# Reset gate of a gated recurrence on fp32 matmuls of the full state, in place of fp16 parts

**Profile.** One profiled execution on the slowest core, in us unless ns is written; L12 is line 12 of the kernel. 1 busy time (PEld: TensorE's weight loads), 2 busy tenths in 40 slices (PEclk: granted clock), 3 DMA queues, 4 the chain that ended last, 5 costly groups with the idle time before them and its releaser, 6 DMA issues.

```text
span 982.7 us, 57487 instructions
## 1 busy us (share of the span) xinstructions
PE 936.0 (95%) x23634; PEld 887.9 (90%) x23634; DVE 480.5 (49%) x2206; ACT 386.0 (39%) x2122; POOL 234.1 (24%) x1046
## 2 busy tenths in 40 slices
PE   4999999999999999999999999999999999999998
PEld 4999999999999999999999999999999999999998
DVE  5444444444444444444444444444444444444444
ACT  3333333343333333433433333334434333343333
POOL 3222222222222222222222222222222222222222
PEclk9555555555555555555555555555555555555555
DMA  2000000000000000000000000000000000000000
GB/s 84 3 11 11 11 11 7 4 11 11 11 11 0 11 11 11 11 7 4 11 11 11 11 0 11 11 11 11 6 5 11 11 11 11 0 11 11 11 5 5
DMA packets 10232, 10.28 MB, mean 10 GB/s; under 512 B 1264, under 2 KB 9712, under 8 KB 10224
## 3 DMA queue, kind: packets, MB, share of 16 engines
q1 hardware_dynamic: 9936, 10.10, 3.3%
q10 hardware_dynamic: 288, 0.07, 0.0%
HBM read 5.97 MB, written 4.19 MB: 10 GB/s over the span
## 4 chain that ended last, share of the span: by engine, by line
PE 81%; DVE 7%; ACT 7%; issue 4%; DMA 1%; SPq 0%; POOL 0%; ACTq 0%; POOLq 0%
PE bank_r L466 23%; PE bank_c L431 20%; PE bank_c L466 17%; PE bank_z L466 16%; DVE halves L377 7%; ACT bank_mix L289 5%; PE bank_z L431 2%; PE bank_r L431 2%; ACT bank_mix L282 2%; DMA wi<-w_input 1%; ACT ws L260 0%; DVE wi L358 0%; SPq L176 0%; ACT xsplit L248 0%; ACT wi L265 0%
## 5 line engine op out<-in xcount | busy, mean ns | idle before, releaser
L466 PE MATMUL bank_r<-halves,ws 128*128 128x8 f16 x6144 | 335.5, 172 | 31.0 <-DVE halves L377 0.2
L466 PEld LDWEIGHTS bank_r<-halves,ws 128*128 128x128 f16 x6144 | 257.8, 108 | 78.6 <-DVE halves L377 71.5
L466 PE MATMUL bank_c<-halves,ws 128*128 128x8 f16 x6144 | 314.6, 174 | 0.0
L466 PE MATMUL bank_z<-halves,ws 128*128 128x8 f16 x6144 | 308.5, 168 | 0.0
L233 POOL TENSOR_TENSOR unscaled<-carry,shrink 128x16 f32<-128x16 f32 x512 | 114.0, 223 | 643.8 <-DVE carry L379 643.8
L372 DVE TENSOR_TENSOR_SCAN bank_memory<-reset_row,bank_c 128x32 f32<-128x32 f32 x512 | 117.1, 229 | 288.0 <-ACT reset_row L278 288.0
L466 PEld LDWEIGHTS bank_z<-halves,ws 128*128 128x128 f16 x6144 | 243.0, 104 | 0.0
L466 PEld LDWEIGHTS bank_c<-halves,ws 128*128 128x128 f16 x6144 | 242.9, 104 | 0.0
L431 PE MATMUL bank_c<-xsplit,wi 128*128 128x64 bf16 x1560 | 210.7, 336 | 3.3 <-DVE wi L358 3.3
L293 ACT ACTIVATE carry<-carry 128x16 f32<-128x16 f32 x512 | 116.1, 227 | 241.0 <-DVE carry L379 241.0
L377 DVE TENSOR_TENSOR_SCAN halves<-bank_mix,carry 128x48 f16<-128x48 f32 x512 | 131.6, 257 | 152.3 <-ACT bank_mix L289 152.3
(11 more groups left out here) (63 smaller groups left out, 220.2 us busy)
## 6 DMA issues: line engine op xcount, KB each, us to landing
X<-x SPq DMA_DIRECT2D x33, 128.0 KB, 2.1
y<-X SPq DMA_DIRECT2D x32, 128.0 KB, 1.7
ws<-w_state SPq DMA_DIRECT2D x2, 384.0 KB, 3.7
wi<-w_input SPq DMA_DIRECT2D x2, 384.0 KB, 5.9
bias<-bias ACTq DMA_DIRECT2D x1, 64.0 KB, 4.2
h_sb<-h ACTq DMA_DIRECT2D x1, 8.0 KB, 3.5
```

The costliest lines, as they stand in the source:

```text
L466: last = nc.tensor.matmul(step_sums(gate, par, sg, o), weights(ws, part, kc, gate, o), half_columns(half, q, kc), start=False, stop=True, ...
```

**Timings so far.**

| what | value |
|---|---|
| median of 3 runs | 983.74 us (983.7 to 984.06) |
| profiled execution, its own time | 984.93 us |
| span of the profile | 982.7 us |
| TensorE matmul (PE) busy | 936.0 us, 95% of the span |
| TensorE weight load (PEld) busy | 887.9 us, 90% |
| VectorE (DVE), ScalarE (ACT), GpSimd (POOL) busy | 480.5, 386.0, 234.1 us |
| mean granted TensorE clock | 0.512 of full speed |
| chain that ended last | PE 81%; DVE 7%; ACT 7%; issue 4% |

**Task.**

```python
def step(h, x_t):
    fused = jax.nn.sigmoid(jnp.concatenate([x_t, h], axis=-1) @ w_W + w_b)
    hidden_state, output_state = jnp.split(fused, 2, axis=-1)
    memory_state = x_t @ wx_W + wx_b + hidden_state * (h @ wh_W + wh_b)
    h_new = output_state * h + (1.0 - output_state) * jnp.tanh(memory_state)
    return (h_new, h_new)
_, hs = jax.lax.scan(step, h0, xT)      # 512 steps
return x + jnp.swapaxes(hs, 0, 1)       # x: (8, 512, 256), h0: (8, 256), fp32
```

**Patch.** The first fp16 part of the reset gate's weights, and the low one, are no longer made; the scaled weights are kept as an fp32 tile instead. In each step the reset gate's twelve fp16 matmuls become four fp32 matmuls, which read the full state and wait for it (`carry_ready`) and no longer for its low half. The order of products in a step changes as well: C's first four now lead, R follows, then the rest of C, and all of Z comes last.

```diff
+        reset_weights = sb("reset_weights", [P, KC, KC * P], fp32)
...
             for kc in range(KC):
-                nc.scalar.activation(ws[:, 0, kc, :], ws32[:, kc, :], ACT.Copy, scale=weight_unit
+                nc.scalar.activation(reset_weights[:, kc, :], ws32[:, kc, 0:KC * P], ACT.Copy, scale=weight_unit
+                                     ).then_inc(scaled_weights, 1)
+                nc.scalar.activation(ws[:, 0, kc, KC * P:], ws32[:, kc, KC * P:], ACT.Copy, scale=weight_unit
                                      ).then_inc(high_weights, 1)
...
-                nc.vector.scalar_tensor_tensor(ws[:, 1, kc, :], ws32[:, kc, :], weight_unit, ws[:, 0, kc, :],
-                                               ALU.mult, ALU.subtract).then_inc(low_weights, 1)
+                nc.vector.scalar_tensor_tensor(ws[:, 1, kc, KC * P:], ws32[:, kc, KC * P:], weight_unit,
+                                               ws[:, 0, kc, KC * P:], ALU.mult, ALU.subtract).then_inc(low_weights, 1)
...
+                    def reset_products():
+                        for o in range(KC):
+                            for kc in range(KC):
+                                last = nc.tensor.matmul(step_sums(R, par, sg, o), reset_weights[:, kc, o * P:(o + 1) * P],
+                                                        half_columns(state, q, kc), start=False, stop=True,
+                                                        skip_group_check=True)
+                        return last
+
                     pe.wait_ge(high_ready, t + (s + 1))
-                    state_products(R, 1, high)
-                    state_products(R, 0, high)
                     state_products(C, 1, high)
+                    pe.wait_ge(carry_ready, t + (s + 1))
+                    reset_products().then_inc(reset_summed, 1)
+                    state_products(C, 0, high)
+                    pe.wait_ge(low_ready, t + (s + 1))
+                    state_products(C, 0, low).then_inc(memory_operands, 1)
                     state_products(Z, 1, high)
-                    pe.wait_ge(low_ready, t + (s + 1))
-                    state_products(R, 0, low).then_inc(reset_summed, 1)
-                    state_products(C, 0, high)
-                    state_products(C, 0, low).then_inc(memory_operands, 1)
                     state_products(Z, 0, high)
                     state_products(Z, 0, low).then_inc(update_summed, 1)
```

More of the change, by code:

```diff
@@ L110, in gated_recurrence @@
         pick_scaled = sem("pick_scaled")
+        scaled_weights = sem("scaled_weights")
         high_weights, low_weights = sem("high_weights"), sem("low_weights")
@@ L450, in _ @@
                     issue(product)
+            pe.wait_ge(scaled_weights, KC)
             pe.wait_ge(low_weights, KC)
```

**Outcome.** New time over old: 1.695, so slower.

| | before | after |
|---|---|---|
| median | 983.74 us | 1667.8 us (1667.67 to 1667.97, 3 runs) |
| ratio | | 1.695 [1.692, 1.699] |
| span of the profile | 982.7 us | 1665.9 us |
| mean granted TensorE clock | 0.512 | 0.506 |

The change makes the kernel slower by 684 us, 1.34 us in each of the 512 steps. The prediction was 1240 us, with a range of 1020 to 1340.

What follows compares the result with a forecast made beforehand. The prediction took TensorE to bound the kernel, by its full stream or the chain through the reset gate. Reset sums 0.45 us later plus 0.05 for moved Z matmuls gave 0.50 x 512 = 256 us, 1240 us in all, range 1020 to 1340.

Steps and rivals of the forecast that it cites:

- a delay of the reset sums delays every step: In TensorE's stream and the step's chain: what delays the reset sums delays everything, so their 0.45 us counts in each step.
- the chain through the reset gate: In steps where TensorE idles 0.28 us, this chain was claimed to set the step.
- The price of four fp32 matmuls, 0.85 us: In the reset sums: the disputed term, shown by no row; four fp32 matmuls at 213 ns each.
- The forecast's 0.45 us: In each step: the reset sums end at 1.05 us, 0.45 us later than before the change.
- The start of the reset sums at 0.2 us: In each step: reset sums can start once the full state is written, at about 0.2 us, counting a wake-up.
- 0.05 us a step for the moved Z matmuls: Four Z matmuls moved behind the reset sums add 0.11 us where TensorE's stream is full, some 0.05 us on average.

**Why the prediction was wrong.**

The main cause of the slowdown is the price of an fp32 matmul with 128 columns of weights: 435 ns each at the granted clock of 0.50, 1.74 us for four, in place of twelve fp16 ones at 26 ns (0.32 us), in TensorE's stream, which lies on the path that sets every step. With four fp16 matmuls in the same place, behind the same wait (the gate's products with low parts were left out), the kernel took 905.0 us and not 1667.8. With the new order of products alone it took 1012.4 us; the remaining 655 us are 1.28 us a step, and the traces show the reset sums ending 1.26 us later in steps with a gap in the stream (2.02 us into the step, 0.76 before) and 1.29 later in full ones.

- **That a delay of the reset sums delays every step: right, but not by the chain named.** The prediction had the chain through the reset gate set the steps in which TensorE idles. The delay came through whole, and TensorE went from 95% to 98% busy. But the chain that ended last passes through the reset sigmoid in neither kernel. Where TensorE idles it goes through Z's products, which TensorE reaches behind the reset gate's, then the update gate's sigmoid and the tanh.
- **The price of four fp32 matmuls, 0.85 us: wrong, by a factor of two, and this is the step that failed.** The forecast's 0.45 us take them to run from 0.2 us to 1.05 us into the step, 213 ns each. That term was the author's estimate; no row shows it, and no run does. The runs showed 1.74 us for the four in steps with a gap and 1.71 in full ones. The trace has two pairs of load and multiply for each fp32 matmul, and they start 213 ns apart (217 ns with the delays at the ends), so that each pair takes as long as two matmuls with 127 columns of fp16 weights, 105 ns each at the same clock. With these 0.87 us more in each step, on average, the sum misses 445 us; 1240 and 445 are 1685, against 1667.8. Whether a pair makes two loads, or one at half the rate, no run here tells.
- **The range: too narrow.** Its upper end, 1340 us, allows by my estimate 100/512/4 = 0.049 us, 49 ns, more for each fp32 matmul than the forecast does. The price was off by 222 ns (435 and 213), and the prediction itself says that no row has such a matmul.
- **Loads and not multiplying set the price.** With 64 columns of weights in place of 128 the pairs started 107 ns apart in place of 213; with 64 moving columns in place of eight they stayed 213 ns apart, and the kernel took 38 us more.
- **The granted clock of 0.50 in the earlier trace rows: it was the same after the change, and it is half of the price.** At the start, with a granted clock of 1.00, the four fp32 matmuls took 0.89 us in place of 1.74 at 0.50. Were that clock held, the kernel would by my estimate, from the fp32 matmuls alone, take 0.85 x 512 = 435 us less, some 1230 us, still slower than before; no run had it held.
- **The start of the reset sums at 0.2 us: right.** In steps with a gap the first fp32 matmul starts 0.15 us behind C's first matmul (506.09 and 505.94 us), as soon as the full state is written. In full steps it is 0.19 us (509.31 and 509.12).
- **0.05 us a step for the moved Z matmuls: right in size, by luck.** The order alone cost 28.6 us, 0.056 us a step. The prediction had 0.11 us where TensorE's stream is full and nothing elsewhere. With the order alone, the one step of eight whose stream sets the pace stayed at 2.03 us, and the other seven went from 1.86 to 1.92, since Z's last products, and the update sigmoid that ScalarE takes ahead of the tanh, come later.

**What to carry to other kernels.**

With few moving columns look for the price of a matmul in its weight load, and count loads and their rate, not matmuls: here, with eight moving columns, twelve fp16 matmuls were 0.32 us and four fp32 ones 1.74, and half the columns of weights took a pair from 213 to 107 ns. Follow what stands behind a delayed group on its engine as well: here TensorE kept the program's order in all 512 steps, and the path went on through the update gate's products. Where no row gives the price of an instruction, the range has to be as wide as what is not known of it: here it allowed 49 ns for a price that was 222 ns off. Work taken off the critical path gains only up to the next wait: with four fp16 reset matmuls, TensorE's wait for the state's low half was on the path, and the kernel took 905 us where 820 to 850 were expected.

**What the runs showed of the hardware.**

- One fp32 matmul of the program is two pairs of load and multiply in the trace, 217 ns each at the granted clock of 0.50 and 0.89/8 = 111 ns at 1.00 (213 and 112 ns from start to start).
- Matmuls in a row overlap: by its own record an fp32 multiply lasts 362 ns on average, and they start 213 ns apart at 0.50.
- The pair's time goes by the columns of weights: 107 ns from start to start with 64, 213 with 128, at 0.50. With 64 moving columns in place of eight it stayed at 213 ns.
- Behind loads of 64 columns, a load of 128 started only when the last of them had ended (506.17 and 506.14 us); behind fp32 loads of 128 columns it started 0.26 us before their end.
- The fp16 stream did not feel the clock: twelve matmuls with 128-column loads took 0.31 us at 1.00 and at 0.50. Those with 127 columns of fp16 weights did: 57 ns a matmul at 1.00 and 105 at 0.50.
- One column of weights fewer made an fp16 matmul four times as dear, 105 ns in place of 26 at the granted clock of 0.50.
- The granted clock fell from 1.00 to 0.50 between 21 and 24 us, with TensorE busy for 2.98 of these 3 us and 2.86 of the 3 before, and the page shows it there to the end, with TensorE 98% busy.
